# Router logits of a fused graph-attention and mixture-of-experts kernel taken from bfloat16 parts instead of float32, with the part-making spread over three engines

### Which function is being tuned?

```python
def reference(x, adj, L0_gnn_*, L0_ffn_*):                 # x (128, 128, 256) float32, adj (128, 128, 128)
    x = x + gnn(layernorm(x), adj, Wv, bv, aw, ab, Wk, bk)
    x = x + ffn(layernorm(x), switch_w, switch_b, expert_w, expert_b)
    return x

def gnn(X, A, Wv, bv, aw, ab, Wk, bk):                     # 128 graphs of 128 nodes, D = 256
    Xw = X @ Wv + bv
    sj = Xw @ aw[:d, 0]; si = Xw @ aw[d:, 0]
    e = leaky_relu(sj[:, None, :] + si[:, :, None] + ab[0], negative_slope=0.2)
    alpha = A * exp(e)
    transition = alpha / (sum(alpha, axis=-1, keepdims=True) + 1e-12)
    H = 0; Xk = X
    for k in range(3):
        H = H + Xk @ Wk[k] + bk[k]
        Xk = einsum('bij,bjd->bid', transition, Xk)
    return relu(H)

def ffn(x, switch_w, switch_b, expert_w, expert_b):        # 16384 tokens, E = 16 experts
    logits = xf @ switch_w.T + switch_b                    # (16384, 16)
    probs = softmax(logits); route_probs = max(probs); routes = argmax(probs)
    pos = running count of the token in its route; keep = pos < capacity   # capacity 1228
    buf[routes, pos] = xf
    y = einsum('ecd,efd->ecf', buf, expert_w) + expert_b
    out = where(keep, y[routes, pos], xf) * route_probs
    return out
```

### What does the change do?

The transposed rows are no longer kept in float32 for the logits. ScalarE's copy of them out of PSUM writes bfloat16 (`xft`); VectorE subtracts that copy from the PSUM rows into a float32 remainder (`xfr`, function `middle_part`), whose upper 16 bits, read in place through a bfloat16 view (`upper`), are the second part; GpSimd subtracts this view from the remainder and writes the third part in bfloat16 (`xf3`, function `last_part`). The centred router weights are split once into three bfloat16 parts side by side (`swp`, function `switch_parts`), so each part of the rows meets 48 columns. The logits of a graph are six bfloat16 products of 48 columns instead of two float32 products of 16 columns, and every column sum is three numbers, which VectorE adds up once per batch (`tensor_reduce` into `lgs`) before it scales them. The products are issued one turn later than before, behind the first hop products of the turn. GpSimd no longer makes the normalised rows `x0` (except for the first four graphs): ScalarE makes them with one activation (`normalised`), with a bias `nr1` that GpSimd computes once per batch. ScalarE's `default_rows` moves from the middle of its turn to the end. The declarations of the new semaphores are left out of the diff.

```diff
--- before.py
+++ after.py
@@ -134,6 +134,7 @@
         ve1 = sb("ve1", [P, 2, G])
         nm1 = sb("nm1", [P, 2, G])
         r1 = sb("r1", [P, 2, G])
+        nr1 = sb("nr1", [P, 2, G])
         mhalf = sb("mhalf", [P, G])
         x0 = sb("x0", [P, RB, D])
         xth = sb("xth", [P, RB, D], F32R)
@@ -154,7 +155,12 @@
         ve2 = sb("ve2", [P, 2, G])
         nm2 = sb("nm2", [P, 2, G])
         swc = sb("swc", [P, KT, E])
-        xft = sb("xft", [P, D])
+        swp = sb("swp", [P, KT, 3, E], BF16)
+        swr = sb("swr", [P, 2, KT, E])
+        xft = sb("xft", [P, 2, D], BF16)
+        xfr = sb("xfr", [P, 2, D])
+        xf3 = sb("xf3", [P, 2, D], BF16)
+        lgs = sb("lgs", [P, G, E])
         lg = sb("lg", [P, G, E])
         mx = sb("mx", [P, G])
         df = sb("df", [P, G, E])
@@ -321,6 +332,17 @@
         def bat(it, rel):
 
             return it * NB + rel // G
+
+        def upper(v):
+
+            return v.bitcast(BF16).rearrange("p (d h) -> p d h", h=2)[:, :, 1]
+
+        def log_span(b2, j, m=1):
+
+            o = (b2 * G + j) * 3 * E
+            return ps_log[:, o:o + m * 3 * E]
+
+        SWS = slice(2 * G * 3 * E, 2 * G * 3 * E + E)
 
         def xr(i):
@@ -512,18 +534,25 @@
                     elif g % G == 0:
 
                         pool.wait_ge(s_ve1, bat(it, g) + 1)
+                        ge(pool, s_x0, it * BODY + g - G)
                         pool.tensor_tensor(r1[:, q, :], ve1[:, q, :], mhalf[:], ALU.pow).then_inc(s_r1, 1)
                         pool.wait_ge(s_r1, bat(it, g) + 1)
-                    ge(pool, s_x0t, it * BODY + g - 1)
-                    alone(pool)
-                    pool.tensor_scalar(x0[:, g % 2, :], xin[:, g % BODY, :], nm1[:, q, g % G:g % G + 1],
-                                       r1[:, q, g % G:g % G + 1], ALU.add, ALU.mult).then_inc(s_x0, 1)
+                        pool.tensor_tensor(nr1[:, q, :], nm1[:, q, :], r1[:, q, :], ALU.mult).then_inc(s_nr1, 1)
+                    if it * BODY + g < G:
+                        ge(pool, s_x0t, g - 1)
+                        alone(pool)
+                        pool.tensor_scalar(x0[:, g % 2, :], xin[:, g % BODY, :], nm1[:, q, g % G:g % G + 1],
+                                           r1[:, q, g % G:g % G + 1], ALU.add, ALU.mult).then_inc(s_x0, 1)
                 if it * BODY + k == 0:
                     pool.wait_ge(d_ewn, 16)
                     pool.tensor_scalar(ewn[:], ewn[:], -1.0, None, ALU.mult).then_inc(s_ewn, 1)
                     pool.wait_ge(s_ewn, 1)
                     for t in range(KT):
                         pool.dma_start(negs[:, t, :], ewn[:]).then_inc(d_neg, 16)
+                if it * BODY + k == 2:
+                    switch_parts()
+                if valid(it, k - LAG_XFT):
+                    last_part(it, k - LAG_XFT)
                 rows_first = it * BODY + k >= B - 1
                 i = woven(it, k - 1)
                 if i is not None and not rows_first:
@@ -549,6 +578,22 @@
                     pool.wait_ge(d_ew[e % EPP], 16 * (e // EPP + 1))
                     pool.dma_start(ewr[:, e % EPP], negs[e:e + 1].to_broadcast([P, KT, D]),
                                    accum_op=ALU.add).then_inc(d_ewd[e % EPP], 16)
+
+            def switch_parts():
+
+                pool.wait_ge(s_swc, 1)
+                pool.tensor_copy(swp[:, :, 0, :], swc[:]).then_inc(s_swp, 1)
+                pool.wait_ge(s_swp, 1)
+                pool.tensor_tensor(swr[:, 0], swc[:], swp[:, :, 0, :], ALU.subtract).then_inc(s_swp, 1)
+                pool.wait_ge(s_swp, 2)
+                pool.tensor_copy(swp[:, :, 1, :], swr[:, 0]).then_inc(s_swp, 1)
+                pool.wait_ge(s_swp, 3)
+                pool.tensor_tensor(swp[:, :, 2, :], swr[:, 0], swp[:, :, 1, :], ALU.subtract).then_inc(s_swp, 1)
+
+            def last_part(it, g):
+
+                pool.wait_ge(s_xfr, it * BODY + g + 1)
+                pool.tensor_tensor(xf3[:, g % 2, :], xfr[:, g % 2, :], upper(xfr[:, g % 2, :]), ALU.subtract).then_inc(s_xf3, 1)
 
             def row_factors(it, g):
                 r = g % BODY
@@ -612,8 +657,10 @@
             pool.wait_ge(s_pc, 10)
             phase_a(pool, slot_fn, -LEAD_X0, 1)
 
+            last_part(IT, BODY - 2)
             for g in range(OUT_LEFT - IT * BODY, G30):
                 row_scatter(IT, g)
+            last_part(IT, BODY - 1)
             tokens(IT, G30)
             pool.wait_ge(s_slot, NG - 1)
             row_scatter(IT, G30)
@@ -658,9 +705,9 @@
                 if valid(it, g):
                     act.wait_ge(s_tt, it * BODY + g + 1)
                     act.copy(tt[:, g % 2, :], ps_t[:, P:2 * P]).then_inc(s_tte, 1)
-                go = k - LAG_OUT
-                if valid(it, go):
-                    default_rows(it, go)
+                gn = k + LEAD_X0
+                if valid(it, gn) and it * BODY + gn >= G:
+                    normalised(it, gn)
                 if valid(it, g):
                     act.wait_ge(s_tz2, it * BODY + g + 1)
                     act.copy(z1[:, g % 2, :], ps_z12[g % 2][:, D:2 * D]).then_inc(s_z1, 1)
@@ -696,6 +743,21 @@
                 i = woven(it, k + 1)
                 if i is not None:
                     norm(i)
+                go = k - LAG_OUT
+                if valid(it, go):
+                    default_rows(it, go)
+
+            def normalised(it, g):
+                q = g // G % 2
+                j = slice(g % G, g % G + 1)
+                if g % G == 0:
+                    act.wait_ge(s_nr1, bat(it, g))
+                if it * BODY + g == G:
+                    act.wait_ge(s_x0, G)
+                act.wait_ge(s_x0t, it * BODY + g - 1)
+                act.activation(x0[:, g % 2, :], xin[:, g % BODY, :], ACT.Identity, bias=nr1[:, q, j],
+                               scale=r1[:, q, j]).then_inc(s_x0, 1)
+
             def scaled_mask(it, g):
                 c = g % 2
                 act.wait_ge(s_ri, it * BODY + g + 1)
@@ -703,7 +765,8 @@
 
             def turned_rows(it, g):
                 act.wait_ge(s_xft, it * BODY + g + 1)
-                act.copy(xft[:], ps_xt[:, D:2 * D]).then_inc(s_xfe, 1)
+                ge(act, s_log, it * BODY + g - 1)
+                act.copy(xft[:, g % 2, :], ps_xt[:, D:2 * D]).then_inc(s_xfe, 1)
 
             def default_rows(it, g):
                 b2 = g // G % 2
@@ -874,6 +937,8 @@
                         dve.wait_ge(s_xfe, n(k - LAG_XFT))
                     dve.tensor_tensor(xtl[:, g % 2, :], ps_xt[:, 0:D], xth[:, g % 2, :].bitcast(F32),
                                       ALU.subtract).then_inc(s_x0l, 1)
+                if valid(it, k - LAG_XFT):
+                    middle_part(it, k - LAG_XFT)
                 if counts is not None:
                     backlog(counts)
                 if chooses is not None:
@@ -1002,6 +1067,12 @@
                 dve.scalar_tensor_tensor(rows[:, r, 0:D], hb[:, g % 2, :], 0.0, xin[:, r, :], ALU.max,
                                          ALU.add).then_inc(s_x1, 1)
 
+            def middle_part(it, g):
+
+                dve.wait_ge(s_xfe, it * BODY + g + 1)
+                ge(dve, s_xf3, it * BODY + g)
+                dve.tensor_tensor(xfr[:, g % 2, :], ps_xt[:, D:2 * D], xft[:, g % 2, :], ALU.subtract).then_inc(s_xfr, 1)
+
             def row_stats(it, g):
                 dve.wait_ge(s_x1, it * BODY + g + 1)
                 dve.bn_stats(st2[:, g % 2, :], rows[:, g % BODY, 0:D]).then_inc(s_st2, 1)
@@ -1023,16 +1094,18 @@
 
                 dve.wait_ge(s_sws, 1)
                 dve.scalar_tensor_tensor(
-                    swc[:], ps_log[:, 2 * G * E:2 * G * E + E].rearrange("p (o e) -> p o e", o=1)
+                    swc[:], ps_log[:, SWS].rearrange("p (o e) -> p o e", o=1)
                     .to_broadcast([P, KT, E]), -1.0 / D, sw[:], ALU.mult, ALU.add).then_inc(s_swc, 1)
 
             def scaled_logits(it, g):
                 b = bat(it, g)
                 r = g % BODY
-                dve.wait_ge(s_log, b + 1)
+                dve.wait_ge(s_log, (b + 1) * G)
+                dve.tensor_reduce(lgs[:], log_span(g // G % 2, 0, G).rearrange("p (g c e) -> p g e c", c=3, e=E),
+                                  AX_X, ALU.add).then_inc(s_lgs, 1)
                 dve.wait_ge(s_r2, b + 1)
-                dve.tensor_tensor(lg[:], per_expert(ps_log[:, g // G % 2 * G * E:(g // G % 2 + 1) * G * E]),
-                                  over_experts(rows[:, r:r + G, RSTD]), ALU.mult).then_inc(s_lgr, 1)
+                dve.wait_ge(s_lgs, b + 1)
+                dve.tensor_tensor(lg[:], lgs[:], over_experts(rows[:, r:r + G, RSTD]), ALU.mult).then_inc(s_lgr, 1)
 
             def add_bias(it, g):
                 b = bat(it, g)
@@ -1305,6 +1378,7 @@
             advanced(c - 1)
             biased_sum(IT, BODY - 1)
             residual(IT, BODY - 1)
+            middle_part(IT, BODY - 2)
             row_stats(IT, BODY - 1)
             row_moments(IT, BODY - 1)
```

(34 more changed lines are left out.)

### Where does the old version spend its time?

How to read it: one execution, slowest core, us unless ns; L and a number is a source line. 1 busy time by engine, 2 the same in 40 slices (tenths; PEclk the granted TensorE clock), 3 DMA queues, 4 the chain that set the end, 5 groups by cost and what they waited for, 6 DMA issues and landing times.

```text
span 717.5 us, 17931 instructions
## 1 busy us (share of the span) xinstructions
PE 692.1 (96%) x4714; PEld 614.4 (86%) x4714; DVE 625.3 (87%) x3001; ACT 523.7 (73%) x1637; POOL 458.8 (64%) x542
## 2 busy tenths in 40 slices
PE   8999999999999999999999999999999999997992
PEld 7888888889999999999998999998999989886882
DVE  6899999989989988989989988989899988889882
ACT  3667778777777777777777777777777777776770
POOL 6446666656667666666667666666666666567775
PEclk9999999999999999999999999999999999998997
DMA  9975666534345444443345444443344423245640
GB/s 275 224 174 149 177 174 171 150 114 133 117 150 163 148 157 143 143 153 118 124 160 157 156 148 151 132 142 111 128 156 147 154 99 108 84 129 181 173 144 1
DMA packets 95458, 104.33 MB, mean 145 GB/s; under 512 B 10729, under 2 KB 85622, under 8 KB 95360
## 3 DMA queue, kind: packets, MB, share of 16 engines
q1 hardware_dynamic: 77104, 65.97, 30.8%
q0 software_dynamic: 15376, 34.30, 15.2%
q10 hardware_dynamic: 2880, 2.92, 1.6%
HBM read 54.13 MB, written 54.76 MB: 152 GB/s over the span
## 4 chain that ended last, share of the span: by engine, by line
PE 85%; DVE 8%; ACT 2%; issue 2%; POOL 1%; DMA 1%; POOLq 0%; DVEq 0%; SPq 0%
PE ps_z12a L1363 11%; PE ps_z12b L1363 11%; PE ps_lgb L1363 10%; PE ps_z0b L1363 7%; PE ps_z0a L1363 7%; PE ps_lga L1478 5%; PE ps_z0a L1446 4%; PE ps_z0b L1446 4%; PE ps_z12b L1425 4%; PE ps_z12a L1425 3%; PE ps_xt L1465 3%; PE ps_xt L1393 3%; PE ps_lgb L1509 3%; PE ps_t L1414 2%; PE ps_t L1439 2%
## 5 line engine op out<-in xcount | busy, mean ns | idle before, releaser
L587 POOL DMA_INDIRECT out<-lent,tok x143 | 146.4, 1024 | 122.2 <-DVE lent L1277 101.6
L574 POOL DMA_INDIRECT rowbuf<-rows,idx x128 | 130.6, 1020 | 52.4 <-issue 26.8
L519 POOL TENSOR_SCALAR x<-xin,nm,r 128x256 f32<-128x256 f32 x128 | 85.5, 673 | 14.9 <-PE ps_xt L1393 9.1
L733 ACT ACTIVATE x<-rin 128x255 f32<-128x255 f32 x143 | 86.8, 608 | 5.1 <-DMA rin<-rowbuf 5.1
L1478 PEld LDWEIGHTS ps_lga<-swc,xft 128*128 128x128 f32 x512 | 76.4, 190 | 10.8
L654 ACT CAST xth<-ps_xt 128x256 fp32r<-128x256 f32 x128 | 47.2, 369 | 49.7 <-PE ps_xt L1393 49.7
L714 ACT ACTIVATE od<-rows,oc,oa 128x256 f32<-128x256 f32 x128 | 77.2, 603 | 0.1
L875 DVE TENSOR_TENSOR xtl<-ps_xt,xth 128x256 fp32r<-128x256 f32 x128 | 54.3, 424 | 20.9 <-ACT xft L706 19.0
L702 ACT ACTIVATE tm<-al,ri 128x128 f32<-128x128 f32 x128 | 51.5, 402 | 25.1 <-DVE ri L970 22.0
L515 POOL TENSOR_TENSOR r<-ve,mhalf 128x4 f32<-128x4 f32 x31 | 32.3, 1041 | 52.9 <-ACT ve L689 52.9
L1478 PE MATMUL ps_lga<-swc,xft 128*128 128x16 f32 x512 | 65.6, 241 | 0.0
(11 more groups left out here) (223 smaller groups left out, 2342.5 us busy)
## 6 DMA issues: line engine op xcount, KB each, us to landing
rin<-rowbuf SPq DMA_DIRECT2D x143, 130.0 KB
out<-od SPq DMA_DIRECT2D x32, 512.0 KB, 5.6
xin<-in_x SPq DMA_DIRECT2D x31, 512.0 KB, 4.3
ain<-in_adj SPq DMA_DIRECT2D x32, 256.0 KB, 4.8
ewr<-in_ewT SPq DMA_DIRECT2D x16, 256.0 KB, 3.2
ewr<-negs POOLq DMA_DIRECT2D x16, 256.0 KB, 4.6
out<-lent,tok POOLq DMA_INDIRECT x143, 2.5
rowbuf<-rin ACTq DMA_DIRECT2D x1, 2080.0 KB, 19.7
```

Of the source, the lines that this page charges most:

```text
L519: pool.tensor_scalar(x0[:, g % 2, :], xin[:, g % BODY, :], nm1[:, q, g % G:g % G + 1], r1[:, q, g % G:g % G + 1], ALU.add, ALU.mult).then_ ...
L574: pool.indirect_dma_start(out=rowbuf, out_offset=bass.IndirectOffsetOnAxis(ap=idx[:, i:i + 1], axis=0), in_=rows[:, r, :], in_offset=None, ...
L587: pool.indirect_dma_start(out=out.rearrange("g n d -> (g n) d"), out_offset=bass.IndirectOffsetOnAxis(ap=tok[:, i % RY:i % RY + 1], axis=0 ...
L733: act.activation(x0[:, xr(i), 0:D - 1], rin[:, i % RI, 0:D - 1], ACT.Identity, bias=rin[:, i % RI, NMR:NMR + 1], scale=rin[:, i % RI, RSTD ...
```

### What were the times without the change?

| what | value |
| --- | --- |
| time, median of 3 (lowest, highest) | 719.45 us (719.41, 719.53) |
| the profiled execution: its time, its span | 719.23 us, 717.5 us |
| mean granted TensorE clock | 0.988 of full speed |
| busy: PE, PEld, DVE, ACT, POOL | 692.1, 614.4, 625.3, 523.7, 458.8 us |
| chain that ended last, by engine | PE 85%, DVE 8%, ACT 2%, issue 2%, POOL 1%, DMA 1% |
| four turns in a row, from the first hop product of one to that of the next | 5.22, 5.02, 5.00, 5.02 us (starts at 350.91, 356.13, 361.15, 366.15, 371.17) |

### Did it help?

The kernel now needs 5.3% more time.

| what | before | after |
| --- | --- | --- |
| time, median | 719.4 us | 757.0 us |
| ratio to before, 95% interval | | 1.0526 (1.0514 to 1.0537) |
| the profiled execution: time, span | 719.2, 717.5 us | 756.2, 754.1 us |
| granted TensorE clock, mean | 0.988 | 0.984 |
| four turns in a row (routing turn, then the next three) | 5.02, 5.22, 5.02, 5.00 us | 5.80, 4.99, 5.06, 5.36 us |

The change made the kernel 5.3% slower. The span grew by 36.6 us: the first 32 turns by 6.9, the next 95, which all but the first hold a woven tile, by 22.5 and the tail by 7.5 us, while the work ahead of the first turn shrank by 0.3. The routing turn, in which VectorE begins the routing of a batch, grew by 0.8 us, the one before it by 0.4 in these rows.

A forecast was written before the change was run, and what follows sets the result against it. TensorE set the pace before; VectorE was to take over at 4.99 / 0.977 = 5.11 us per turn, 0.04 longer than before, plus 5 us in all, giving 723 us from 719.4 (range 712 to 731).

The forecast's parts named there:

- That TensorE gains 0.2 us per turn: TensorE's logits: six bfloat16 products take 0.16 to 0.25 us, saving 0.2 us per turn, about 25 us over 128 turns.
- That VectorE's load grows by 0.34 us per turn and 0.08 for the sum, to 4.99: VectorE per turn: remainder adds 0.34 us, sum over parts 0.08, so its 4.57 us become 4.99.
- That VectorE would keep the 97.7% of its fullest turn, so that a turn is 5.11 us: VectorE stays 97.7% busy, as in the routing turn: 4.99 / 0.977 = 5.11 us per turn, 0.04 longer than before.
- the routing turn comes to about 5.5 us: VectorE's fullest turn, already busy 5.08 of 5.20 us, gets both additions and comes to about 5.5 us.
- That all turns are alike: All 128 turns were priced from the middle stretch's average turn, 0.04 us longer; the first turns got no separate term.
- That light turns absorb the pass: Light turns, where VectorE waits some 0.3 us for ScalarE's copy, absorb their added VectorE work.
- That the products' new place is neutral: Logits' products issued one turn later: the prediction gave this place no cost of its own in the turns.
- That GpSimd trades one pass for another at no cost: GpSimd swaps one pass for another and ends no wait for long; no cost was added for it.
- 1 to 2 us of growth: The tail after the turns: it gains nothing and its last logits come 1 to 2 us later.
- That ScalarE ends no wait for long: ScalarE goes from 77% to about 88% busy, but ends no wait for long.
- The strongest rival that I named: VectorE's waits vanish as it lags behind TensorE: turn 4.99 us, time about 711 us; chance of any faster result 0.34.

### Why was the prediction wrong?

I expected 723 us (712 to 731), a small loss, because VectorE would take over from TensorE at 5.11 us per turn. The time was 757.0 us: the direction was right, the size was about ten times too small, 37.6 us in place of 3.6.

**The main cause.** The remainder that VectorE subtracts in every turn, 0.33 us of its sequence, costs more than the shorter products give back. With the logits moved behind the last hop products the kernel takes 741.8 us; with that remainder taken away from it as well, 716.8 us; with GpSimd's subtraction gone too, 705.5 us, which is 13.9 below the kernel before. So the loss of 37.6 us is 15.2 for the place of the logits one turn later, 25.0 for the remainder and 11.3 for GpSimd's subtraction, less the 13.9. These are prices in this order of steps; the remainder alone, added to the kernel before, cost 14.8 us (719.5 to 734.3). By stage, in us of the profiled executions (the first 32 turns have no expert tile, the next 95 have one each, all but the first; about 10 us stand ahead of them):

| kernel | the first 32 turns | the next 95 turns | tail |
| --- | --- | --- | --- |
| before the change | 132.9 | 481.6 | 92.9 |
| changed | 139.8 | 504.1 | 100.4 |
| changed, logits behind the last hop products | 140.6 | 488.9 | 99.8 |
| and VectorE's remainder left out | 132.2 | 475.7 | 97.6 |
| and GpSimd's subtraction left out | 131.4 | 469.1 | 93.0 |

**That TensorE gains 0.2 us per turn: right in direction, and in size as far as the runs tell.** Six bfloat16 products passed in 0.16 us from the first to the start of the next instruction, and with both remainder passes left out the 95 turns took 4.94 us each in place of 5.07, TensorE busy for 199.99 of 200 us again.

**That VectorE's load grows by 0.34 us per turn and 0.08 for the sum, to 4.99: right for the passes** (0.33 us from start to start; the sum 0.46 us once in four turns, 0.11 per turn), a little high for the whole: VectorE was busy for 4.86 us of a turn (91.6% of 5.31), 4.57 before.

**That VectorE would keep the 97.7% of its fullest turn, so that a turn is 5.11 us: this step failed.** In the changed kernel VectorE was busy for 91.6% of the stretch from 200 to 400 us, and a turn took 5.31 us on average (504.1 / 95). The step took a share seen in one turn, in which TensorE was the limit and VectorE hardly waited, for a speed that VectorE could hold in every turn. VectorE, ScalarE and TensorE wait for each other within a turn: TensorE's products make the attention columns, VectorE adds to them, TensorE transposes them, ScalarE takes the exponentials, VectorE multiplies. A pass put into that way moves what is behind it, and waits remain on VectorE: 0.42 us for logits in the routing turn, 0.43 us for ScalarE's copy in the turn before it. Most of the miss in these turns came through the logits' place: with the logits put back VectorE was busy for 94.1%, and a turn took 5.15 us.

The step also averaged what the prediction itself had put into one turn. It said that the routing turn comes to about 5.5 us and that the light turns absorb their share. A routing turn of 5.5 us and three light turns of together 15.24 us, as before, make 5.19 us per turn and not 5.11, about 15 us more than before over 128 turns (an estimate from these numbers), where the forecast had 5. The 5.5 us were not well founded either: the busy 5.08 us were read over a stretch of 5.20 us though the routing turn takes 5.02, and 5.08, 0.34 and 0.3 add up to 5.7. Over the turn alone VectorE was busy for 4.90 us, the same share, which with both additions makes 5.5. Measured were 5.80 us, and 5.28 with the logits put back.

**That all turns are alike: a term put at nothing.** The sum was made from the turns with an expert tile. In the first 32 turns VectorE was busy for 92.9 of 100 us already before the change, at 4.15 us per turn, and the remainder cost more there: 8.4 us over 32 turns (140.6 to 132.2), 0.26 each, against 13.2 us over the next 95 (488.9 to 475.7), 0.14 each. Of the growth that was left with the logits put back, 7.7 us lie in the first 32 turns, 7.3 in the next 95 and 6.9 in the tail.

The Trainium skill says, on its page "Perfetto Trace Analysis", section "Identifying the Most-Contended Engine", that the busy share of the matmuls is no good measure of how near TensorE is to its limit, and that the arithmetic done against the peak and the weight loads' busy share are to be read. This case's traces agree as to the matmuls: they were busy for 200.00 of 200 us before the change, and for 199.99 in the kernel without both passes, whose turns are 0.13 us shorter; the weight loads' share fell from 180.6 to 168.8 of 200 us. That VectorE stood near its limit as well is shown by the 14.8 us that its remainder cost when it alone was added to the kernel before.

**That light turns absorb the pass: right in the kernel before, half right in the changed one.** With the remainder alone added to the kernel before, the light turns were 5.04 to 5.22 us in most batches (5.00 to 5.22 before), and the routing turn rose from 5.02 to 5.21. In the changed kernel the turn before the routing turn rose from 5.00 to 5.36 us.

**That the products' new place is neutral: I didn't price it, and it cost 15.2 us,** all of it in the 95 turns. The last logits of a batch were made in the turn ahead of its routing; now they are made in the same turn, and VectorE stood 0.42 us for them. Also, the float32 products had stood between the last hop products and the expert's first product, which needs VectorE's low part; with them gone from there TensorE's weight loads stood idle for 13.4 us of 200 ahead of that product, and for 5.4 with the logits put back. The profile names VectorE's low part for only 2.0 us of TensorE's idle time there, so that this is what covered the rest is argued, not shown. Moving VectorE's sum behind the remainder, to take the 0.42 us off, made it slower still (765.3 us): a wait of 0.31 us for ScalarE's copy appeared that the first wait had covered, and the scaling of the logits, now beside GpSimd's subtraction, took 0.41 us in place of 0.23. How the 15.2 us divide between the two effects was not separated.

**That GpSimd trades one pass for another at no cost: wrong by 11.3 us,** the price of its pass with VectorE's remainder gone (716.8 against 705.5 us), with what it holds up of VectorE's small instructions. In the tail, which grew from 92.9 to 100.4 us where I had forecast 1 to 2 us of growth, the pass cost 4.6 us (97.6 against 93.0). In the trace of the changed kernel:

```profile
DVE lg L1108 <- POOL rows L601: 3.7, 1, 3.7
```

VectorE waits 3.7 us for the last batch's reciprocal roots, which GpSimd makes behind the last third part and two scatters of rows; before the change this wait was 0.4 us, and without GpSimd's pass it is gone.

**That ScalarE ends no wait for long: its move did not make the loss.** It was busy for 81% of the stretch from 200 to 400 us (88% forecast). With the normalised rows given back to GpSimd and the default rows put back in the middle of ScalarE's turn the changed kernel was slower (763.0 us), and the kernel with the logits put back too (755.9 against 741.8 us). VectorE's waits for ScalarE's copy are real, 5.3 us in 200, but they were 6.9 before the change; with ScalarE's part undone they were 2.8, and the kernel was slower all the same. And with ScalarE's new work kept but both remainder passes gone the kernel took 705.5 us. That no part of ScalarE's new order costs anything is not shown.

**The strongest rival that I named,** that VectorE's waits vanish and the time is 711 us, did not come about: in no run with VectorE's remainder did it run through a batch without waits. The range of 712 to 731 us had no room for the logits' place, for a dearer first stage or for GpSimd's pass.

### What carries over to other kernels?

When a change takes work from the engine that is 100% busy and gives some to one at 90%, don't price the second by its load alone: add the pass to the kernel as it is and measure, since a pass in the middle of a turn that several engines share can delay what is behind it. Price each stage by its own rows: here the stage without expert tiles had VectorE at 93% before the change, and paid nearly twice as much per turn. If the added work falls on one turn of four, add up the four turns and don't divide a mean load by one turn's share. Look at what an instruction that moves away had covered, what it stood ahead of and which wait it hid, and whether what it makes is now needed in the same turn. A turn's share of busy time, taken where another engine was the limit, isn't a speed that the engine can hold when it is the limit itself.

### What did the runs show of the hardware?

A pass on GpSimd can stop a small VectorE instruction until it ends. With GpSimd's subtraction of 0.62 us beside it, the scaling of the logits (128x64, both operands in SBUF) took 978 ns in place of 225, once in four turns, and the kernel took 730.8 us in place of 716.8. The two kernels differ only in when GpSimd's pass may start, so that is the price of its place; the meeting with the scaling is its largest part (the routing turn was 5.7 us in place of 4.95), but other small instructions met the pass in either kernel, among them a mask over 128x16 integers, which in the faster one took 454 ns in place of 158. In the changed kernel that meeting is there as well, VectorE and then GpSimd:

```profile
381.35 0.39 DVE L1226 TENSOR_SCALAR full<-left 128x16 int32<-128x16 int32 x1
...
381.10 0.61 POOL L596 TENSOR_TENSOR xf<-xfr 128x256 bf16<-128x256 f32 x1 [0.53 <-DVE xfr L1074]
```

The mask ends at 381.74 us and the pass at 381.71. The Trainium skill's page "SBUF — State Buffer", section "SBUF: two separate sides", states that VectorE and GpSimd share a pair of ports that one instruction locks for its whole length, for VectorE instructions in a two-port mode, or with two SBUF inputs when GpSimd's instruction reads SBUF, and that the other engine is blocked until it ends. The ends agree with that here (352.18 us for the scaling, 352.09 for the pass), and so does the kernel with VectorE's sum behind the remainder, where the scaling began 0.27 us after the pass, took 413 ns and ended 0.07 us behind it. In the kernel of 730.8 us the recorded start of the scaling lies 0.27 us ahead of the pass's, which by that page should have given it the ports; spans on GpSimd are rough in this profile, and no run here settles it. The mask has one input in SBUF, and no run shows in which mode it runs.
